# A transformer layer with adaptive normalisation: another lead-in to its pipeline of batches

## The chip, the cores and the metric

The kernel runs on one core of a Trainium2 chip. The metric is the device time of one execution in microseconds, as the median of three runs.

## The reference

All tensors are fp32. There are 16 batches of 128 tokens with 144 features, and 16 heads of 9 features.

```python
ada = jax.nn.silu(t_emb) @ w_ada + b_ada
shift_a, scale_a, gate_a, shift_f, scale_f, gate_f = jnp.split(ada, 6, axis=-1)
x = x + gate_a[:, None, :] * _attn(_modulate(_ln(x), shift_a, scale_a), w_qkv, b_qkv, w_proj, b_proj)
h = _modulate(_ln(x), shift_f, scale_f)
h = jax.nn.gelu(h @ w_fc1 + b_fc1, approximate=True) @ w_fc2 + b_fc2
return x + gate_f[:, None, :] * h
```

`_modulate(x, shift, scale)` is `x * (1 + scale) + shift`, with one shift and one scale per batch and feature, and `_attn` is softmax attention with its projections.

## The kernel before

Each engine has its own program, and semaphores order them. The 16 batches go in groups of two; the lead-in makes the adaptive vectors (`ada_product`), handles the first two groups, and then a loop of units `u` runs attention, each unit with the scores of batch `u + 2`, the exponents of `u + 1` and the values of `u`. The feed-forward part follows, by groups. Of 144 features 128 go through the main product; the 16 left over and the bias are a second product, in fp32 for the first group (`hlf`, `wf`) and as sums of bf16 parts for the others (`hl`, `wl`, whose parts GpSimd makes in `left_parts` and `weight_adds`). For these parts the shifts and scales of the 16 features are needed on every partition: they go through DRAM and come back broadcast (`bl`), and for groups 1 and 2 a product with `ones` makes them (`bl_first`). The order in which VectorE, TensorE and ScalarE take up the work of the first two groups sets when the loop begins; the products for the gates and for the second modulation stand in units 0 and 1 of the loop.

Of the kernel before, what the change touches and what calls it, by code (L numbers as in the profile page):

```python
# [14 lines left out]
HD = D // H  # L15
# [49 lines left out]
def build(nc, x, cond, w_main, w_left, w_few, w_fc2, w_ada, masks, out):  # L65
    ctx = ExitStack()
    with ctx:
# [12 lines left out]
        left_d = nc.dram_tensor("left_d", [B, 4 * LEFT], F32, kind="Internal").ap()  # L80
# [27 lines left out]
        bl = sb("bl", [P, B, 4 * LEFT])  # L108
        gates = sb("gates", [P, B, 2 * D])
        ones = sb("ones", [B, P])  # L110
        spread = sb("spread", [B, FIRST, 2 * LEFT])
        bl_first = sb("bl_first", [P, FIRST, 2 * LEFT])
# [18 lines left out]
        hlf = sb("hlf", [P, GT])  # L131
# [27 lines left out]
        left_out, bl_in, gate_out = sem("left_out"), sem("bl_in"), sem("gate_out")  # L159
# [6 lines left out]
        spread_ready, spread_done, first_ready = sem("spread_ready"), sem("spread_done"), sem("first_ready")  # L166
# [47 lines left out]
        def maxima_bank(b):  # L214
            return bank((2, 0)[b] if b < 2 else 6)[:, 0:N]
# [18 lines left out]

        @block.sync
        def _(sp):
# [4 lines left out]
            def left_rows_load(n, lo, hi):  # L243
                sp.dma_start(wlf[:, lo:hi], w_left[:, lo:hi]).then_inc(wl_in[n], 16)

            sp.dma_start(cs[:, :, :], cond).then_inc(cond_in, 16)
            x_load(0)
            sp.dma_start(wa[:, :, 0:2 * D], w_ada[:, :, 0:2 * D]).then_inc(wa_in[0], 16)
            sp.dma_start(wm[:, C_K:C_Q], w_main[:, C_K:C_Q]).then_inc(wk_in, 16)
            sp.dma_start(wf[0:2 * LEFT, :], w_few).then_inc(wf_in, 16)  # L250
            sp.dma_start(wm[:, C_Q:C_P], w_main[:, C_Q:C_P]).then_inc(wqv_in, 16)
            x_load(1)
            sp.dma_start(few[:, :], masks).then_inc(few_in, 16)
# [6 lines left out]
            left_rows_load(1, C_P, C_F)  # L260
            sp.dma_start(wm[:, C_P:C_F], w_main[:, C_P:C_F]).then_inc(wp_in, 16)
# [19 lines left out]
            sp.wait_ge(fourth_set, 1)  # L281
            fourth_heads(2)
            sp.wait_ge(gates_copied, 1)
            sp.dma_start(gate_d, gate_r[:, :]).then_inc(gate_out, 16)
            sp.wait_ge(gate_out, 16)
# [4 lines left out]

            gates_load(0, 0, 0, 4)
            gates_load(1, 0, 4, B)
# [23 lines left out]
        def _(pool):  # L316
            nc.gpsimd.memset(ident[:, :], 0.0).then_inc(ident_zero, 1)
# [5 lines left out]
            nc.gpsimd.memset(mhalf[:, :], -0.5).then_inc(ones_set, 1)  # L323
            nc.gpsimd.memset(zeros[:, :], 0.0).then_inc(ones_set, 1)
# [4 lines left out]
            nc.gpsimd.memset(vp[:, :, :].rearrange("p r w -> p (r w)"), 0.0).then_inc(slots_set, 1)  # L329
            pool.wait_ge(ones_set, 6)  # L330

            def rstd(g):
                c = slice(g * GB, (g + 1) * GB)
                pool.wait_ge(ve_ready, g + 1)
                nc.gpsimd.tensor_tensor(rs[:, c], ve[:, c], mhalf[:, 0:GB], ALU.pow).then_inc(rs_ready, 1)  # L335
# [8 lines left out]
            def left_parts(G):  # L344

                ph, g, p, n = G // GROUPS, G % GROUPS, G % RING, G - 1
                src, at_batch = (bl_first, g * GB - GB) if G <= FIRST // GB else (bl, g * GB)
                shift, scale = 2 * ph * LEFT, (2 * ph + 1) * LEFT
                sh = src[:, at_batch:at_batch + GB, shift:shift + LEFT]
# [7 lines left out]
                nc.gpsimd.tensor_tensor(lm[:, :, :], xn[:, p, :, P:D], src[:, at_batch:at_batch + GB, scale:scale + LEFT],  # L357
# [43 lines left out]
            rstd(0)  # L401
            rstd(1)
            pool.wait_ge(first_ready, 1)
            left_parts(1)
            rstd(2)
            for step in range(4):
                weight_adds(step)
            left_parts(2)
            pool.wait_ge(few_in, 16)
            nc.gpsimd.tensor_copy(k4[:, 2, :], few[:, 4 + PACK:5 + PACK].to_broadcast([P, GT])).then_inc(fourth_set, 1)  # L410

            for u in range(0, LAST_UNIT + 1):
                if u == 0:
                    rstd(3)
                if u == 1:
                    pool.wait_ge(bl_in, 16)
                    left_parts(3)
# [43 lines left out]
        def _(act):  # L461
            act.wait_ge(cond_in, 16)
            nc.scalar.activation(ce[:, :], cs[:, :], ACT.Exp, scale=-1.0).then_inc(silu_exp, 1)


            act.wait_ge(ada_done, 1)
            nc.scalar.activation(mod[:, 1, :], bank(3)[:, 0:B], ACT.Copy, bias=1.0).then_inc(mod_ready, 1)
            nc.scalar.activation(modl[:, 1, :], bank(3)[0:LEFT, B:2 * B], ACT.Copy, bias=1.0).then_inc(mod_ready, 1)

            def left_rows_copy(f, src):  # L470
                act.wait_ge(ada_done, f + 2)
# [18 lines left out]
            def modulate(G, src):  # L490
                ph, g, p = G // GROUPS, G % GROUPS, G % RING
                act.wait_ge(xt_done, G + 1)
                for b in range(GB):
# [3 lines left out]
                                         scale=mod[:, 2 * ph + 1, s:s + 1]).then_inc(ht_ready, 1)  # L497

# [24 lines left out]
            def keys_copy(g):  # L523
                act.wait_ge(b_done, g)
                if g == 1:
                    both_copy(g % RING, slice(0, GT), bank(4)[:, 0:GT], False).then_inc(both_copied, 1)
# [6 lines left out]
            def queries_copy(g):  # L533
                act.wait_ge(q_done, g)
                nc.scalar.activation(qt[:, g % RING, 0, :], bank(6 if g == 1 else 5)[:, 0:GT], ACT.Copy).then_inc(q_copied, 1)
# [7 lines left out]
            def first_copies(b, both, queries):  # L543

                act.wait_ge((b0_done, q0_done)[b], b + 1)
                both_copy(0, tok(b), both, b == 1).then_inc(both0_copied, 1)
                act.wait_ge(q0_done, b + 1)
                nc.scalar.activation(qt[:, 0, 0, tok(b)], queries, ACT.Copy).then_inc(q0_copied, 1)

            def gelu(g, c):  # L550
# [3 lines left out]
                if g >= 2:  # L554
# [3 lines left out]
            left_rows_copy(0, bank(0)[0:B])  # L558
# [4 lines left out]
            act.wait_ge(spread_done, 1)  # L563
            nc.scalar.activation(bl_first[:, :, :].rearrange("p b w -> p (b w)"), bank(0)[:, 0:FIRST * 2 * LEFT],
                                 ACT.Copy).then_inc(first_ready, 1)
# [12 lines left out]
            left_copy(2)  # L578

            for u in range(0, LAST_UNIT + 1):  # L580
# [51 lines left out]
        def _(dve):  # L632
            nc.vector.memset(warm[:, :], 1.0).then_inc(warm_set, 1)
            nc.vector.memset(ct[CBIAS:CBIAS + 1, 1, :], 1.0).then_inc(silu_ready, 1)
            nc.vector.memset(ones[:, :], 1.0).then_inc(set_by_dve, 1)
            nc.vector.memset(hlf[:, :], 0.0).then_inc(hlf_zero, 1)
            dve.wait_ge(hlf_zero, 1)
            nc.vector.memset(hlf[0:2 * LEFT, :], 1.0).then_inc(set_by_dve, 1)
            nc.vector.memset(wf[2 * LEFT:P // 2, :], 0.0).then_inc(set_by_dve, 1)
            nc.vector.memset(wf[P // 2:P, :], 0.0).then_inc(set_by_dve, 1)  # L640
# [5 lines left out]
            dve.wait_ge(silu_step, 2)  # L646
            nc.vector.tensor_tensor(ct[:, 0, :], cs[:, 0, :], ce[:, 0, :], ALU.mult).then_inc(silu_ready, 1)
            nc.vector.tensor_tensor(ct[0:CBIAS, 1, :], cs[0:CBIAS, 1, :], ce[0:CBIAS, 1, :], ALU.mult).then_inc(silu_ready, 1)

            def slots(r):  # L650
                v = vp[:, r, :].rearrange("p (j w) -> p j w", w=VSTEP)[:, :, 0:QUADS * TILE]
                return v.rearrange("p j (a x) -> p a j x", x=TILE)
# [16 lines left out]
            statistics(0)  # L669
# [12 lines left out]
            dve.wait_ge(rs_ready, 1)  # L682
            normalise(0)
            dve.wait_ge(ada_done, 1)
            nc.vector.tensor_copy(mod[:, 0, :], bank(2)[:, 0:B]).then_inc(mod_ready, 1)
            nc.vector.tensor_copy(modl[:, 0, :], bank(2)[0:LEFT, B:2 * B]).then_inc(mod_ready, 1)
# [618 lines left out]
```

## Time and profile before

| what | value |
|---|---|
| time, median of 3 (lowest to highest) | 155.69 us (155.26 to 155.84) |
| the profiled execution's own time | 156.13 us |
| its span | 154.1 us |
| TensorE busy (weight loads apart) | 145.9 us, 95% |
| VectorE / ScalarE / GpSimd busy | 98.8 / 91.6 / 82.6 us |
| the chain that ended last | TensorE 78%, VectorE 12%, issue, ScalarE and DMA 2% each |
| granted TensorE clock | 0.9 or more in all 40 slices |

The span is what the trace covers of the profiled execution. The chain is followed back from the last instruction, at each step to what released it; its shares say which engine the end waited for. Busy time off the chain can grow without moving the end.

### The profile page before, as it was taken

The numbers are of one execution on the slowest core, as the hardware profiler recorded it, in microseconds if no ns is written. First come the engines' busy times: TensorE is split into PE (matmuls) and PEld (weight loads), VectorE is DVE, ScalarE is ACT, GpSimd is POOL, SyncE is SP. The second block draws the span as 40 slices with busy tenths as digits, with TensorE's granted clock in tenths as the row PEclk, the third lists the DMA queues.
The fourth block names the chain that finished last, engine by engine and source line by source line (L and its number), as shares of the span: only waits on it lengthen the run. The fifth ranks groups of instructions, "written<-read, shape, count | busy, mean of one in ns | idle before, by whom it ended". The sixth has DMA issues, their size and how long they took to land.

```text
span 154.1 us, 4975 instructions
## 1 busy us (share of the span) xinstructions
PE 145.9 (95%) x1941; PEld 116.5 (76%) x1941; DVE 98.8 (64%) x290; ACT 91.6 (59%) x215; POOL 82.6 (54%) x238
## 2 busy tenths in 40 slices
PE   7988798999999999999999999999999999999992
PEld 2666566687877778788878887776799889888882
DVE  6579899478698698898788888863263443111102
ACT  3057975477888585496477568558942652562240
POOL 7107741744685973682780883647658777412110
PEclk9999999999999999999999999999999999999999
DMA  2892350004720049100100000000000111110111
GB/s 72 245 268 56 96 189 4 22 16 137 195 79 18 19 98 210 34 7 4 28 5 4 24 7 0 6 0 4 0 0 4 40 40 38 43 38 0 38 38 38
DMA packets 11832, 8.35 MB, mean 54 GB/s; under 512 B 1097, under 2 KB 11138, under 8 KB 11810
## 3 DMA queue, kind: packets, MB, share of 16 engines
q1 hardware_dynamic: 11810, 8.05, 19.6%
q8 instruction: 15, 0.25, 0.7%
q14 instruction: 7, 0.06, 0.1%
HBM read 6.23 MB, written 1.20 MB: 48 GB/s over the span
## 4 chain that ended last, share of the span: by engine, by line
PE 78%; DVE 12%; issue 2%; ACT 2%; DMA 2%; SPq 2%; ACTq 0%; DVEq 0%
PE upper L1224 13%; PE upper L926 9%; PE lower L917 8%; PE upper L907 7%; PE lower L977 6%; PE upper L898 6%; PE upper L977 5%; PE upper L867 3%; DVE nm L725 3%; PE upper L933 2%; PE lower L954 2%; DVE nm L731 2%; DMA k<-kt 2%; PE lower L943 2%; PE upper L910 2%
## 5 line engine op out<-in xcount | busy, mean ns | idle before, releaser
L506 ACT ACTIVATE ex<-lower 128x1024 f32<-128x1024 f32 x32 | 31.0, 1020 | 23.0 <-PE lower L917 23.0
L725 DVE TENSOR_REDUCE nm<-upper 128x4 f32<-128x512 f32 x32 | 20.6, 685 | 6.6 <-PE upper L910 6.6
L1224 PE MATMUL upper<-w,hg 128*128 128x144 f32 (+2 forms) x160 | 21.3, 286 | 0.0
L1224 PEld LDWEIGHTS upper<-w,hg 128*128 128x128 f32 (+2 forms) x160 | 20.2, 189 | 0.6
L731 DVE TENSOR_REDUCE nm<-upper 128x8 f32<-128x1024 f32 x16 | 19.4, 1215 | 0.0
L556 ACT ACTIVATE hg<-lower 128x256 f32<-128x256 f32 (+1 forms) x21 | 7.9, 382 | 16.9 <-PE lower L978 16.7
L926 PE MATMUL upper<-ex,vp 128*32 128x128 f32 x512 | 17.3, 276 | 0.4 <-DVE nm L725 0.4
L372 POOL TENSOR_TENSOR km<-kt,few 128x768 f32<-128x768 f32 x6 | 8.8, 1468 | 15.2 <-ACT kt L528 15.2
L907 PE MATMUL upper<-km,qt 32*128 32x384 f32 x128 | 14.8, 531 | 1.1 <-DVE qa L739 0.6
L835 DVE TENSOR_TENSOR fr<-upper,gates 128x144 f32<-128x144 f32 x16 | 4.7, 305 | 16.3 <-PE upper L1224 16.2
L926 PEld LDWEIGHTS upper<-ex,vp 128*32 128x32 f32 x512 | 13.0, 109 | 2.6 <-issue 0.9
L917 PE MATMUL lower<-qa,km 32*128 32x128 f32 x384 | 14.5, 276 | 0.0
L898 PE MATMUL upper<-ht,wm 128*128 128x256 f32 x42 | 13.5, 410 | 0.6 <-DVE nm L725 0.6
L495 ACT ACTIVATE ht<-lower,mod 128x128 f32<-128x128 f32 x32 | 12.9, 458 | 1.8 <-PE lower L893 1.3
L917 PEld LDWEIGHTS lower<-qa,km 32*128 32x128 f32 x384 | 12.6, 186 | 0.5 <-issue 0.5
L445 POOL TENSOR_TENSOR yo<-fr,x 128x144 f32<-128x144 f32 x14 | 6.7, 488 | 11.6 <-DVE fr L835 11.6
L977 PE MATMUL lower<-ht,wm 128*128 128x256 f32 (+1 forms) x42 | 12.3, 381 | 0.0
L977 PE MATMUL upper<-ht,wm 128*128 128x256 f32 (+1 forms) x38 | 11.5, 389 | 0.0
L335 POOL TENSOR_TENSOR rs<-ve,mhalf 128x2 f32<-128x2 f32 x8 | 5.6, 702 | 9.7 <-DVE ve L667 9.7
L392 POOL TENSOR_TENSOR x<-pr,xs 128x144 f32<-128x144 f32 x16 | 7.8, 490 | 3.3 <-DVE pr L761 3.3
L761 DVE TENSOR_TENSOR pr<-upper,gates 128x144 f32<-128x144 f32 x16 | 4.9, 306 | 7.3 <-PE upper L934 7.3
L910 PEld LDWEIGHTS upper<-k,qt 32*128 32x128 f32 x128 | 7.0, 185 | 3.3
(161 smaller groups left out, 337.0 us busy)
## 6 DMA issues: line engine op xcount, KB each, us to landing
gates<-gate_d SPq DMA_DIRECT2D x1, 1152.0 KB, 7.4
out_x<-yo SPq DMA_DIRECT2D x7, 144.0 KB, 1.9
gates<-gate_d SPq DMA_DIRECT2D x1, 864.0 KB, 6.3
xs<-in_x SPq DMA_DIRECT2D x4, 144.0 KB, 2.6
xs<-in_x SPq DMA_DIRECT2D x2, 288.0 KB, 5.7
bl<-left_d SPq DMA_DIRECT2D x1, 512.0 KB, 4.9
qt<-kt SPq DMA_DIRECT2D x6, 64.0 KB
k<-kt SPq DMA_DIRECT2D x24, 9.0 KB
```

The lines of the kernel that those rows point to most:

```text
L372: nc.gpsimd.tensor_tensor(km[:, p, :, :], kt[:, p, 0:1, :].to_broadcast([P, PACK, GT]), few[:, 2:2 + PACK, None].to_broadcast([P, PACK, GT ...
L495: nc.scalar.activation(ht[:, p, b * N:(b + 1) * N], src[:, b * N:(b + 1) * N], ACT.Identity, bias=mod[:, 2 * ph, s:s + 1], scale=mod[:, 2 ...
L506: nc.scalar.activation(ex[:, b % 2, 2 * i:2 * i + 2, :], lower[:, 2 * i:2 * i + 2, :], ACT.Exp, scale=SCALE).then_inc(ex_ready, 1)
L725: nc.vector.tensor_reduce(nm[:, r, TILE * j + MROW:TILE * j + MROW + 4], bank(4 + j).rearrange("p (h m) -> p h m", h=4), AX.X, ALU.max, ne ...
L731: nc.vector.tensor_reduce(nm[:, r, 2 * TILE:4 * TILE].rearrange("p (j w) -> p j w", w=TILE)[:, :, MROW:MROW + 4], upper[:, 2:4, :].rearran ...
L898: nc.tensor.matmul(dst, wm[:, w], ht[:, p, :], start=True, stop=False)
L907: nc.tensor.matmul(bank(4 + j)[:, 0:PACK * N].rearrange("p (a m) -> p a m", a=PACK), qt[rows(j), g % RING, 0, t], km[rows(j), g % RING, :, ...
L910: nc.tensor.matmul(bank(4 + j)[:, PACK * N:4 * N], qt[rows(j), g % RING, 1, t], key_of(g, PACK, j, t), start=True, stop=True).then_inc(p1_ ...
L917: mm = nc.tensor.matmul(bank(j)[:, a * N:(a + 1) * N], key_of(g, a, j, t), qa[rows(j), b % 2, a // PACK, :], start=True, stop=True)
L926: mm = nc.tensor.matmul(bank(4)[rows(a), (j // 3) * N:(j // 3 + 1) * N], vp[:, b % VRING, col + a * TILE:col + (a + 1) * TILE], ex[:, b % ...
L977: nc.tensor.matmul(dst, wm[:, w], ht[:, p, :], start=True, stop=False)
L1224: mm = nc.tensor.matmul(bank(6 + b)[:, 0:D], hg[0:n, g % 2, c, b * N:(b + 1) * N], w2[0:n, c, :], start=(c == 0), stop=(c == NCH - 1))
```

## The change

The first two batches are normalised, transposed and modulated one by one, with keys ahead of the other chunks. The second group's leftover features go through fp32 as the first group's do, so its bf16 parts and `bl_first` go away. GpSimd normalises groups 1 and 2, makes the products of the SiLU and clears `wf`, and ScalarE issues the first load of `w_ada`. The broadcast rows make their way through DRAM in two parts. The gates' products and those of the second modulation move out of the loop's units 0 and 1 into the lead-in, with their copies on ScalarE. Some statistics and memsets of VectorE stand elsewhere or on GpSimd, and the weights' last casts come later.

```diff
...
+            x_load(0)
             sp.dma_start(cs[:, :, :], cond).then_inc(cond_in, 16)
-            x_load(0)
-            sp.dma_start(wa[:, :, 0:2 * D], w_ada[:, :, 0:2 * D]).then_inc(wa_in[0], 16)
...
+            sp.dma_start(wa[:, :, 2 * D:6 * D], w_ada[:, :, 2 * D:6 * D]).then_inc(wa_in[1], 16)
             x_load(2)
             left_rows_load(0, 0, C_P)
-            sp.dma_start(wa[:, :, 2 * D:6 * D], w_ada[:, :, 2 * D:6 * D]).then_inc(wa_in[1], 16)
             x_load(3)
+            left_rows_out(0)
             x_load(4)
             x_load(5)
...
-            sp.wait_ge(rows_ready, 4)
-            sp.dma_start(left_d, left_r[:, :]).then_inc(left_out, 16)
-            sp.wait_ge(left_out, 16)
-            sp.dma_start(bl[:, :, :], bass.AP(tensor=left_d.tensor, offset=left_d.offset,
-                         ap=[[0, P], [1, B * 4 * LEFT]])).then_inc(bl_in, 16)
+            left_rows_out(1)
+            sp.wait_ge(gates_copied, 1)
+            sp.dma_start(gate_d, gate_r[:, :]).then_inc(gate_out, 16)
             left_rows_load(2, C_F, WCOLS)
+            left_rows_in(1)
...
+            pool.wait_ge(silu_step, 2)
+            nc.gpsimd.tensor_tensor(ct[:, 0, :], cs[:, 0, :], ce[:, 0, :], ALU.mult).then_inc(silu_ready, 1)
+            nc.gpsimd.tensor_tensor(ct[0:CBIAS, 1, :], cs[0:CBIAS, 1, :], ce[0:CBIAS, 1, :], ALU.mult).then_inc(silu_ready, 1)
...
+            for b in range(GB):
+                pool.wait_ge(ve_first, b + 1)
+                nc.gpsimd.tensor_tensor(rs[:, b:b + 1], ve[:, b:b + 1], mhalf[:, 0:1], ALU.pow).then_inc(rs_first, 1)
             nc.gpsimd.memset(zeros[:, :], 0.0).then_inc(ones_set, 1)
...
+            pool.wait_ge(slots_set, 1)
+            for r in range(VRING):
+                nc.gpsimd.memset(slots(r)[:, :, :, HD], 1.0).then_inc(slots_set, 1)
...
+            def normalise_first(g):
+                for b in range(g * GB, (g + 1) * GB):
+                    pool.wait_ge(rs_ready, g)
+                    ins = nc.gpsimd.tensor_scalar(xn[:, g, b % GB, :], xs[:, b, :], mv[:, b, 0:1], rs[:, b:b + 1],
+                                                  ALU.subtract, ALU.mult)
+                ins.then_inc(xn_ready, 1)
...
-            rstd(0)
             rstd(1)
-            pool.wait_ge(first_ready, 1)
-            left_parts(1)
+            normalise_first(1)
+            weight_adds(0)
+            weight_adds(1)
             rstd(2)
-            for step in range(4):
-                weight_adds(step)
+            normalise_first(2)
+            pool.wait_ge(bl_in[0], 16)
             left_parts(2)
+            weight_adds(2)
+            weight_adds(3)
             pool.wait_ge(few_in, 16)
...
+            act.dma_start(wa[:, :, 0:2 * D], w_ada[:, :, 0:2 * D]).then_inc(wa_in[0], 16)
...
             act.wait_ge(mod_ready, 4)
+            modulate_first(0, bank(1)[:, 0:N])
+            left_rows_copy(0, bank(0)[0:B, 448:448 + 2 * LEFT])
+            modulate_first(1, bank(2)[:, 0:N])
             act.wait_ge(few_in, 16)
-            modulate(0, bank(1))
             first_copies(0, bank(6)[:, 0:N], bank(7)[:, 0:N])
...
             weight_casts(1)
-            first_copies(1, bank(3)[:, 0:N], bank(3)[:, N:2 * N])
-            left_rows_copy(1, bank(0)[0:B, P:P + 2 * LEFT])
+            first_copies(1, bank(3)[:, 0:N], bank(0)[:, 0:N])
+            act.wait_ge(gates_done, 1)
+            nc.scalar.activation(gate_r[:, :], bank(0)[0:B, N:N + 2 * D], ACT.Copy).then_inc(gates_copied, 1)
+            left_rows_copy(1, bank(0)[0:B, 416:416 + 2 * LEFT])
             modulate(1, bank(1))
-            left_copy(1)
+            act.wait_ge(hlf_zero, 2)
+            left_first(1, bank(2)[0:LEFT, 0:GT])
+            act.wait_ge(f1_mod_done, 1)
+            for q in range(2):
+                nc.scalar.activation(mod[:, 2 + q, :], bank(3)[:, 3 * N + q * B:3 * N + (q + 1) * B], ACT.Copy,
+                                     bias=float(q)).then_inc(mod_ready, 1)
             weight_casts(2)
-            weight_casts(3)
             exponents(0)
+            queries_copy(1)
             keys_copy(1)
-            queries_copy(1)
             modulate(2, bank(1))
             left_copy(2)
...
-                if u == 0:
-                    act.wait_ge(gates_done, 1)
-                    nc.scalar.activation(gate_r[:, :], bank(7)[0:B, 0:2 * D], ACT.Copy).then_inc(gates_copied, 1)
-                if u == 1:
-                    act.wait_ge(f1_mod_done, 1)
-                    for q in range(2):
-                        nc.scalar.activation(mod[:, 2 + q, :], bank(7)[:, q * B:(q + 1) * B], ACT.Copy, bias=float(q))\
-                            .then_inc(mod_ready, 1)
-                    act.wait_ge(mod_ready, 6)
...
+            nc.vector.memset(hg[96:97, :, NCH - 1, :], 1.0).then_inc(set_by_dve, 1)
...
-            statistics(0)
+
+            dve.wait_ge(x_in[0], 16)
+            for b in range(GB):
+                nc.vector.bn_stats(st[:, b, :], xs[:, b, :]).then_inc(stat_step, 1)
+                dve.wait_ge(stat_step, b + 1)
+                nc.vector.bn_aggr(mv[:, b, :], st[:, b, :]).then_inc(mv_ready, 1)
+                dve.wait_ge(mv_ready, b + 1)
+                nc.vector.tensor_scalar(ve[:, b:b + 1], mv[:, b, 1:2], EPS, None, ALU.add).then_inc(ve_first, 1)
...
-            dve.wait_ge(rs_ready, 1)
-            normalise(0)
...
             keys_first(0, tok(0), bank(6)[:, 0:N])
-            mask_first(0, bank(5))
             statistics(1)
-            statistics(2)
-            dve.wait_ge(rs_ready, 2)
-            normalise(1)
 
...
             row_maxima(0, lambda: mask_first(1, bank(2)))
             add_maxima(0)
-            dve.wait_ge(rs_ready, 3)
-            normalise(2)
+            statistics(2)
             row_maxima(1)
             dve.wait_ge(k_done, 1)
-            nc.vector.tensor_tensor(km[:, 1, :, :], bank(5)[:, None, 0:GT].to_broadcast([P, PACK, GT]),
+            nc.vector.tensor_tensor(km[:, 1, :, :], bank(4)[:, None, 0:GT].to_broadcast([P, PACK, GT]),
                                     few[:, 2:2 + PACK, None].to_broadcast([P, PACK, GT]), ALU.mult).then_inc(km1_ready, 1)
             add_maxima(1)
-            keys_first(1, slice(0, GT), bank(4)[:, 0:GT])
-            nc.vector.memset(hg[96:97, :, NCH - 1, :], 1.0).then_inc(set_by_dve, 1)
-            dve.wait_ge(slots_set, 1)
-            for r in range(VRING):
-                nc.vector.memset(slots(r)[:, :, :, HD], 1.0).then_inc(set_by_dve, 1)
+            keys_first(1, slice(0, GT), bank(6)[:, 0:GT])
+            dve.wait_ge(slots_set, 1 + VRING)
             values_copy(0)
-            statistics(3)
 
             for u in range(0, LAST_UNIT + 1):
                 if is_batch(u + 2):
                     row_maxima(u + 2)
+                if u == 0:
+                    statistics(3)
                 if u in (1, 3, 5, 6):
...
-            keep_warm(12)
+            keep_warm(8)
...
+                left, w = (hlf[:, b * N:(b + 1) * N], wf[:, C_V:C_P]) if b < FIRST else (hl[:, p, t], wl[:, C_V:C_P])
                 nc.tensor.matmul(bank(2)[:, 0:D], ht[:, p, t], wm[:, C_V:C_P], start=True, stop=False)
...
-            def first_chunk(b, col, dst, signal):
-                w = slice(col, col + P)
-                nc.tensor.matmul(dst, wm[:, w], ht[:, 0, tok(b)], start=True, stop=False)
-                nc.tensor.matmul(dst, wf[:, w], hlf[:, tok(b)], start=False, stop=True).then_inc(signal, 1)
+            def first_chunk(lo, hi, col, dst, signal):
+
+                w, p, t = slice(col, col + P), lo // GB, slice(lo % GB * N, lo % GB * N + (hi - lo) * N)
+                nc.tensor.matmul(dst, wm[:, w], ht[:, p, t], start=True, stop=False)
+                nc.tensor.matmul(dst, wf[:, w], hlf[:, lo * N:hi * N], start=False, stop=True).then_inc(signal, 1)
...
             pe.wait_ge(consts, 2)
-            pe.wait_ge(ones_set, 6)
+            pe.wait_ge(xn_first, 1)
+            nc.tensor.transpose(bank(1)[:, 0:N], xn[:, 0, 0, 0:P], ident[:, :])
+            nc.tensor.transpose(bank(4)[0:LEFT, 0:N], xn[:, 0, 0, P:D], ident[:, :]).then_inc(xt_first, 1)
+            keep_warm(1)
             pe.wait_ge(xn_ready, 1)
-            for b in range(GB):
-                nc.tensor.transpose(bank(1)[:, b * N:(b + 1) * N], xn[:, 0, b, 0:P], ident[:, :])
-                mm = nc.tensor.transpose(bank(4)[0:LEFT, b * N:(b + 1) * N], xn[:, 0, b, P:D], ident[:, :])
-            mm.then_inc(xt_done, 1)
-            keep_warm(2)
+            pe.wait_ge(mod_ready, 4)
+            nc.tensor.transpose(bank(2)[:, 0:N], xn[:, 0, 1, 0:P], ident[:, :])
+            nc.tensor.transpose(bank(3)[0:LEFT, 0:N], xn[:, 0, 1, P:D], ident[:, :]).then_inc(xt_done, 1)
...
-            first_chunk(1, C_K, bank(2)[:, 0:N], k0_done)
-            first_chunk(1, C_B, bank(3)[:, 0:N], b0_done)
-            first_chunk(1, C_Q, bank(3)[:, N:2 * N], q0_done)
-            pe.wait_ge(first_ready, 1)
+            pe.wait_ge(rows_ready, 2)
+            first_chunk(1, 2, C_K, bank(2)[:, 0:N], k0_done)
+            first_chunk(1, 2, C_Q, bank(0)[:, 0:N], q0_done)
+            first_chunk(1, 2, C_B, bank(3)[:, 0:N], b0_done)
             pe.wait_ge(wa_in[1], 16)
-            ada_product(bank(0)[0:B, P:P + 2 * LEFT], 0, 0, False, (slice(None), slice(3, 5), slice(P, D))).then_inc(ada_done, 1)
-            turn(1, bank(1)[:, 0:GT], bank(1)[0:LROWS, GT:GT + GT // 2].bitcast(BF16))
+            pe.wait_ge(q0_copied, 2)
+            ada_product(bank(0)[0:B, N:N + 2 * D], 0, 0, False, (slice(None), slice(2, 6, 3), slice(None)))
+            ada_product(bank(0)[0:B, 416:416 + 2 * LEFT], 0, 0, False, (slice(None), slice(3, 5), slice(P, D)))\
+                .then_inc(gates_done, 1)
+            pe.wait_ge(xn_ready, 2)
+            for b in range(GB):
+                nc.tensor.transpose(bank(1)[:, b * N:(b + 1) * N], xn[:, 1, b, 0:P], ident[:, :])
+            pe.wait_ge(km0_ready, 2)
+            for b in range(GB):
+                mm = nc.tensor.transpose(bank(2)[0:LEFT, b * N:(b + 1) * N], xn[:, 1, b, P:D], ident[:, :])
+            mm.then_inc(xt_done, 1)
             pe.wait_ge(max_ready, 3)
-            pe.wait_ge(km0_ready, 2)
+            pe.wait_ge(gates_copied, 1)
+            pe.wait_ge(rows_ready, 4)
             turn_maxima(0)
-
-            pe.wait_ge(km0_ready, 2)
             pe.wait_ge(both0_copied, 2)
-            pe.wait_ge(q0_copied, 2)
+            for q in range(2):
+                mm = ada_product(bank(3)[:, 3 * N + q * B:3 * N + (q + 1) * B], (3 + q) * D, P)
+            mm.then_inc(f1_mod_done, 1)
             scores_q(1)
             pe.wait_ge(qa_ready, 1)
-            pe.wait_ge(first_ready, 1)
-            pe.wait_ge(rows_ready, 4)
             pe.wait_ge(ht_ready, 2 * GB)
-            pe.wait_ge(hl_ready, 1)
+            pe.wait_ge(hlf_ready, 2 * GB)
+            pe.wait_ge(mod_ready, 6)
             scores_k(0)
-            pe.wait_ge(wl_ready, 1)
+            pe.wait_ge(max_ready, 4)
+            first_chunk(2, 4, C_K, bank(4)[:, 0:GT], k_done)
             pe.wait_ge(max_ready, 5)
-            chunk(1, C_K, bank(5)[:, 0:GT], k_done)
-            chunk(1, C_B, bank(4)[:, 0:GT], b_done)
+            first_chunk(2, 4, C_Q, bank(5)[:, 0:GT], q_done)
             pe.wait_ge(max_ready, 6)
             pe.wait_ge(ex_ready, 1)
             turn_maxima(1)
-            pe.wait_ge(wl_ready, 2)
-            chunk(1, C_Q, bank(6)[:, 0:GT], q_done)
+            first_chunk(2, 4, C_B, bank(6)[:, 0:GT], b_done)
+            pe.wait_ge(set_by_dve, 1)
+            pe.wait_ge(ones_set, 6)
+            pe.wait_ge(ex_ready, 2)
             turn(2, bank(1)[:, 0:GT], bank(1)[0:LROWS, GT:GT + GT // 2].bitcast(BF16))
-            pe.wait_ge(ex_ready, 2)
             value_rows(0)
 
             for u in range(0, LAST_UNIT + 1):
...
-                if u == 0:
-                    after_maxima(u, 3)
-                    ada_product(bank(7)[0:B, 0:2 * D], 0, 0, False, (slice(None), slice(2, 6, 3), slice(None)))\
-                        .then_inc(gates_done, 1)
-                if u == 1:
-                    after_maxima(u, 3)
-                    for q in range(2):
-                        mm = ada_product(bank(7)[:, q * B:(q + 1) * B], (3 + q) * D, P)
-                    mm.then_inc(f1_mod_done, 1)
                 if is_batch(u - 2):
...
```

## Rows read from the trace of the kernel before

**Rows 1.** Chain of waits, the start: start us, us, engine and line, instructions.

```profile
...
1.05 5.09 PE upper L867 x12
...
```

**Rows 2.** Chain of waits, VectorE's normalising and clearing in the lead-in.

```profile
...
12.29 0.59 DVE xn L678 x2
...
16.52 0.72 DVE xn L678 x2
...
21.96 0.48 DVE hg L785
...
```

**Rows 3.** Chain of waits, units 0 and 1: adaptive products, leftover products of the value rows.

```profile
...
27.06 1.07 PE upper L874 x4
...
28.86 0.24 PE lower L955 x2
...
32.83 0.92 PE upper L874 x8
...
34.87 0.06 PE lower L955
...
```

More of the change, by code:

```diff
@@ L107, in build @@
         gate_r = sb("gate_r", [B, 2 * D])
-        bl = sb("bl", [P, B, 4 * LEFT])
+        bl = [sb(f"bl{f}", [P, B, 2 * LEFT]) for f in range(2)]
         gates = sb("gates", [P, B, 2 * D])
-        ones = sb("ones", [B, P])
-        spread = sb("spread", [B, FIRST, 2 * LEFT])
-        bl_first = sb("bl_first", [P, FIRST, 2 * LEFT])
         xs = sb("xs", [P, B, D])
@@ L130, in build @@
         hl = sb("hl", [LROWS, RING, GT], BF16)
-        hlf = sb("hlf", [P, GT])
+        hlf = sb("hlf", [P, FIRST * N])
         qt = sb("qt", [P, RING, 2, GT])
@@ L158, in build @@
         x_in = [sem(f"x_in{i}") for i in range(len(LOADS))]
-        left_out, bl_in, gate_out = sem("left_out"), sem("bl_in"), sem("gate_out")
+        left_out, bl_in, gate_out = [sem(f"left_out{f}") for f in range(2)], [sem(f"bl_in{f}") for f in range(2)], sem("gate_out")
         gates_in = [sem("gates_in0"), sem("gates_in1"), sem("gates_in2")]
@@ L165, in build @@
             "silu_exp", "silu_step", "silu_ready", "ada_done", "mod_ready", "rows_ready"))
-        spread_ready, spread_done, first_ready = sem("spread_ready"), sem("spread_done"), sem("first_ready")
+        wf_zero, xt_first, xn_first, ve_first, rs_first = (sem(n) for n in (
+            "wf_zero", "xt_first", "xn_first", "ve_first", "rs_first"))
         f1_mod_done, gates_done, gates_copied = sem("f1_mod_done"), sem("gates_done"), sem("gates_copied")
@@ L233, in rows, with slots @@
             return slice(TILE * j, TILE * (j + 1))
+        def slots(r):
+            v = vp[:, r, :].rearrange("p (j w) -> p j w", w=VSTEP)[:, :, 0:QUADS * TILE]
+            return v.rearrange("p j (a x) -> p a j x", x=TILE)
         @block.sync
@@ L244, in left_rows_load, with left_rows_out, left_rows_in @@
                 sp.dma_start(wlf[:, lo:hi], w_left[:, lo:hi]).then_inc(wl_in[n], 16)
+            def left_rows_out(f):
+                sp.wait_ge(rows_ready, 2 * f + 2)
+                sp.dma_start(left_d[f], left_r[:, 2 * f * LEFT:2 * (f + 1) * LEFT]).then_inc(left_out[f], 16)
+            def left_rows_in(f):
+                src = left_d[f]
+                sp.wait_ge(left_out[f], 16)
+                sp.dma_start(bl[f][:, :, :], bass.AP(tensor=src.tensor, offset=src.offset,
+                             ap=[[0, P], [1, B * 2 * LEFT]])).then_inc(bl_in[f], 16)
+            x_load(0)
             sp.dma_start(cs[:, :, :], cond).then_inc(cond_in, 16)
-            x_load(0)
-            sp.dma_start(wa[:, :, 0:2 * D], w_ada[:, :, 0:2 * D]).then_inc(wa_in[0], 16)
             sp.dma_start(wm[:, C_K:C_Q], w_main[:, C_K:C_Q]).then_inc(wk_in, 16)
+            sp.wait_ge(wf_zero, 1)
             sp.dma_start(wf[0:2 * LEFT, :], w_few).then_inc(wf_in, 16)
+            sp.dma_start(few[:, :], masks).then_inc(few_in, 16)
             sp.dma_start(wm[:, C_Q:C_P], w_main[:, C_Q:C_P]).then_inc(wqv_in, 16)
             x_load(1)
-            sp.dma_start(few[:, :], masks).then_inc(few_in, 16)
+            sp.dma_start(wa[:, :, 2 * D:6 * D], w_ada[:, :, 2 * D:6 * D]).then_inc(wa_in[1], 16)
             x_load(2)
             left_rows_load(0, 0, C_P)
-            sp.dma_start(wa[:, :, 2 * D:6 * D], w_ada[:, :, 2 * D:6 * D]).then_inc(wa_in[1], 16)
             x_load(3)
+            left_rows_out(0)
             x_load(4)
@@ L289, in gates_load @@
                              ap=[[0, P], [2 * D, hi - lo], [1, D]])).then_inc(gates_in[i], 16)
+            sp.wait_ge(gate_out, 16)
             gates_load(0, 0, 0, 4)
+            sp.wait_ge(fourth_set, 1)
+            fourth_heads(2)
             gates_load(1, 0, 4, B)
@@ L316, in _ @@
         def _(pool):
+            nc.gpsimd.memset(wf[:, :], 0.0).then_inc(wf_zero, 1)
             nc.gpsimd.memset(ident[:, :], 0.0).then_inc(ident_zero, 1)
@@ L344, in left_parts @@
             def left_parts(G):
[L346 to L349, printed above, removed]
+                ph, g, p, n = G // GROUPS, G % GROUPS, G % RING, G - 2
+                src = bl[ph][:, g * GB:(g + 1) * GB]
+                sh = src[:, :, 0:LEFT]
                 L = lt[:, p, :, 0:SPLIT_ROWS].rearrange("p b (r w) -> p b r w", w=LEFT)
@@ L497, in modulate, with modulate_first, left_first @@
                                          scale=mod[:, 2 * ph + 1, s:s + 1]).then_inc(ht_ready, 1)
+            def modulate_first(b, src):
+                act.wait_ge((xt_first, xt_done)[b], 1)
+                nc.scalar.activation(ht[:, 0, tok(b)], src, ACT.Identity, bias=mod[:, 0, b:b + 1],
+                                     scale=mod[:, 1, b:b + 1]).then_inc(ht_ready, 1)
+            def left_first(G, src):
+                for b in range(G * GB, (G + 1) * GB):
+                    nc.scalar.activation(hlf[0:LEFT, b * N:(b + 1) * N], src[:, tok(b)], ACT.Identity,
+                                         bias=modl[:, 0, b:b + 1], scale=modl[:, 1, b:b + 1]).then_inc(hlf_ready, 1)
             def left_copy(G):
@@ L634, in _ @@
             nc.vector.memset(ct[CBIAS:CBIAS + 1, 1, :], 1.0).then_inc(silu_ready, 1)
-            nc.vector.memset(ones[:, :], 1.0).then_inc(set_by_dve, 1)
             nc.vector.memset(hlf[:, :], 0.0).then_inc(hlf_zero, 1)
             dve.wait_ge(hlf_zero, 1)
-            nc.vector.memset(hlf[0:2 * LEFT, :], 1.0).then_inc(set_by_dve, 1)
-            nc.vector.memset(wf[2 * LEFT:P // 2, :], 0.0).then_inc(set_by_dve, 1)
-            nc.vector.memset(wf[P // 2:P, :], 0.0).then_inc(set_by_dve, 1)
+            nc.vector.memset(hlf[0:2 * LEFT, :], 1.0).then_inc(hlf_zero, 1)
+            nc.vector.memset(hg[96:97, :, NCH - 1, :], 1.0).then_inc(set_by_dve, 1)
             dve.wait_ge(silu_exp, 1)
@@ L801, in _ @@
                     if G < GROUPS:
-                        dve.wait_ge(rs_ready, G + 1)
+                        dve.wait_ge(rs_ready, G)
                     else:
@@ L908, in scores_q @@
                                      qt[rows(j), g % RING, 0, t], km[rows(j), g % RING, :, t], start=True, stop=True)
+                if fourth:
+                    fourth()
                 for j in range(QUADS):
@@ L980, in _, with fourth_of_first @@
             pe.wait_ge(consts, 2)
-            pe.wait_ge(ones_set, 6)
+            pe.wait_ge(xn_first, 1)
+            nc.tensor.transpose(bank(1)[:, 0:N], xn[:, 0, 0, 0:P], ident[:, :])
+            nc.tensor.transpose(bank(4)[0:LEFT, 0:N], xn[:, 0, 0, P:D], ident[:, :]).then_inc(xt_first, 1)
+            keep_warm(1)
             pe.wait_ge(xn_ready, 1)
-            for b in range(GB):
-                nc.tensor.transpose(bank(1)[:, b * N:(b + 1) * N], xn[:, 0, b, 0:P], ident[:, :])
-                mm = nc.tensor.transpose(bank(4)[0:LEFT, b * N:(b + 1) * N], xn[:, 0, b, P:D], ident[:, :])
-            mm.then_inc(xt_done, 1)
-            keep_warm(2)
+            pe.wait_ge(mod_ready, 4)
+            nc.tensor.transpose(bank(2)[:, 0:N], xn[:, 0, 1, 0:P], ident[:, :])
+            nc.tensor.transpose(bank(3)[0:LEFT, 0:N], xn[:, 0, 1, P:D], ident[:, :]).then_inc(xt_done, 1)
             pe.wait_ge(wk_in, 16)
             pe.wait_ge(wf_in, 16)
-            pe.wait_ge(set_by_dve, 4)
+            pe.wait_ge(hlf_zero, 2)
             pe.wait_ge(ht_ready, 1)
             pe.wait_ge(hlf_ready, 1)
-            first_chunk(0, C_B, bank(6)[:, 0:N], b0_done)
-            first_chunk(0, C_K, bank(5)[:, 0:N], k0_done)
+            first_chunk(0, 1, C_K, bank(5)[:, 0:N], k0_done)
             pe.wait_ge(wqv_in, 16)
-            first_chunk(0, C_Q, bank(7)[:, 0:N], q0_done)
-            pe.wait_ge(spread_ready, 1)
-            pe.wait_ge(set_by_dve, 1)
-            nc.tensor.matmul(bank(0)[:, 0:FIRST * 2 * LEFT], ones[:, :], spread[:, :, :].rearrange("b f w -> b (f w)"),
-                             start=True, stop=True).then_inc(spread_done, 1)
+            first_chunk(0, 1, C_Q, bank(7)[:, 0:N], q0_done)
+            first_chunk(0, 1, C_B, bank(6)[:, 0:N], b0_done)
+            def fourth_of_first():
+                pe.wait_ge(both0_copied, 1)
+                pe.wait_ge(fourth_keys, 1)
             pe.wait_ge(km0_ready, 1)
-            pe.wait_ge(both0_copied, 1)
-            pe.wait_ge(fourth_keys, 1)
             pe.wait_ge(q0_copied, 1)
+            fourth_of_first()
             scores_q(0)
@@ L1015, in _ @@
+            pe.wait_ge(km0_ready, 2)
+            for b in range(GB):
+                mm = nc.tensor.transpose(bank(2)[0:LEFT, b * N:(b + 1) * N], xn[:, 1, b, P:D], ident[:, :])
+            mm.then_inc(xt_done, 1)
             pe.wait_ge(max_ready, 3)
-            pe.wait_ge(km0_ready, 2)
+            pe.wait_ge(gates_copied, 1)
+            pe.wait_ge(rows_ready, 4)
             turn_maxima(0)
-            pe.wait_ge(km0_ready, 2)
             pe.wait_ge(both0_copied, 2)
-            pe.wait_ge(q0_copied, 2)
+            for q in range(2):
+                mm = ada_product(bank(3)[:, 3 * N + q * B:3 * N + (q + 1) * B], (3 + q) * D, P)
@@ L1099, in _ @@
                     if u == 0:
+                        pe.wait_ge(wl_ready, 1)
                         pe.wait_ge(ht_ready, GB * (g + 1))
-                        pe.wait_ge(hl_ready, g)
+                        pe.wait_ge(hl_ready, g - 1)
                     after_maxima(u, 2)
@@ L1107, in _ @@
                     after_maxima(u, 2)
+                    if u == 1:
+                        pe.wait_ge(wl_ready, 2)
                     chunk(g, C_Q, bank(5)[:, 0:GT], q_done)
```

86 lines of the change are left out of this document (33 added, 53 removed).

## The prediction

> Where the change acts, two engines bound the kernel in turn. The start hangs on twelve warming products of TensorE, 5.09 us of the chain [rows 1]. From about 10 to 24 us the chain is nearly all VectorE, and from 24.7 to 41 us all TensorE, so what leaves TensorE in units 0 and 1 shortens the kernel one for one.
>
> Removed from that TensorE stretch are the products for the gates and for the second modulation, 1.07 + 0.92 = 1.99 us [rows 3]. Added to it are the value rows of batches 2 and 3: their leftover product in fp32 takes 0.24 us in place of 0.06, so 2 x 0.18 = 0.36 us [rows 3]. The loop alone gives back 1.6 us.
>
> In the lead-in VectorE loses two normalisings and a memset, 0.59 + 0.72 + 0.48 = 1.8 us of its chain [rows 2], and four fewer warming products free 1.7 us [rows 1], of which about 1 us counts, because the SiLU and the weights are ready only shortly before. But the adaptive products (1.99 us) now stand ahead of the first maxima's transposition and the second scores, and three chunks of group 1 gain an fp32 product each, about 0.18 x 256/144 = 0.32 us more, 1 us in all. ScalarE gets the copies of the gates and the second modulation between them. So I expect TensorE and ScalarE to take over the bound there and eat most of the 2.8 us: the loop begins only about 0.6 us earlier.
>
> The sum: 155.7 - 1.6 - 0.6 = 153.5 us.
>
> The strongest way to the other side: the new lead-in becomes a serial chain, scores, product, ScalarE's copy, transposition, scores, with the weight casts ahead of the copies, and values of unit 0 begin 2 us later than before; then the 1.6 us are lost and the time is 156.1 us.
>
> I predict 153.5 us, 151.7 to 155.4 us in 8 cases of 10. Chances: faster by over 0.5% 0.73, within 0.5% 0.15, slower by over 0.5% 0.12.

## The result and the profile after

The changed kernel is slower.

| | before | after |
|---|---|---|
| time, median of 5 (lowest to highest) | 155.35 us (155.16 to 155.84) | 160.72 us (160.21 to 162.72) |
| ratio after to before | | 1.0351, 95% interval 1.0277 to 1.0425 |
| the profiled execution / its span | 156.13 / 154.1 us | 162.72 / 160.7 us |

A median counts all executions, a ratio only those within 1.5% of the fastest of their kernel. The profiled execution of after is the longest of its five; the readings below hold for the shape of the loss, and the sizes are taken from the runs of the experiments.

The page of after: busy time of TensorE, its busy tenths and granted clock in 40 slices, and the shares of the chain by engine.

```profile
PE 150.9 (94%) x1939; PEld 121.5 (76%) x1939; DVE 99.1 (62%) x276; ACT 92.1 (57%) x217; POOL 85.9 (53%) x243
...
PE   7797999949999899999999999999999999999993
...
PEclk9999999978999999999999999999999999999999
...
PE 78%; DVE 6%; ACT 5%; POOL 5%; DMA 2%; issue 2%; SPq 0%; POOLq 0%
```

TensorE does about the same instructions and is busy 5.0 us longer than before (145.9 us). One slice has fallen to 4 tenths, and the granted clock falls in that slice and the next. VectorE's share of the chain has halved, ScalarE's has grown from 2 to 5%, and GpSimd is new in it.

The chain of waits of after, with the lines that answer to the groups shown of before: start us, us, engine and line, instructions.

```profile
1.23 2.92 DMA cs<-in_cond
...
5.53 2.66 PE lower L898 x20
...
10.39 0.43 PE upper L999 x2
...
13.44 1.66 PE upper L933 x8
...
22.46 1.69 POOL xn L357 x2
...
29.53 1.13 DVE nm L757
...
30.69 0.52 DVE st L685 x2
31.21 0.23 DVE mv L693 x2
...
31.46 0.18 DVE ve L695
...
31.71 0.72 POOL rs L364
...
32.45 1.91 DVE xn L713 x2
34.36 0.34 DVE qa L765
...
34.84 1.66 PE upper L933 x8
...
41.51 0.25 PE lower L983 x2
```

Lines of the chain of before to set beside these: the adaptive products, a product of 128 columns, the values of unit 0, the scores of batch 4.

```profile
6.14 1.42 PE lower L874 x20
...
9.44 0.24 PE upper L970 x2
...
24.69 1.08 PE upper L926 x32
...
34.94 0.86 PE upper L907 x8
```

Four things are to be seen.

- The warming products [rows 1] have left the chain. A load (`cs`), the SiLU and the adaptive products stand there instead, and these 20 instructions take 2.66 us, against 1.42 us in the chain of before. A product of 128 columns (L999) takes 0.43 us against 0.24 us, and the first scores (L933) 1.66 us against 0.93 us. In this execution TensorE works at half its rate from 5.53 us to about 17.3 us.
- VectorE's normalising of group 2 [rows 2] is GpSimd's now, and takes 1.69 us in place of 0.72 us.
- The adaptive products have left units 0 and 1, and the value rows of batch 2 take the fp32 product's 0.25 us, both as forecast [rows 3].
- In unit 0 there is a new chain: the maxima of batch 2, the statistics of group 3 (the fourth group, since they are numbered from 0), GpSimd's power, a normalising of 1.91 us, the maxima's sum (`qa`), and then the scores of batch 3. Before, these statistics stood ahead of the maxima.

The granted clock and the busy time by stretch in after: us, the stretch's length, busy us (instructions) of each engine, then granted clock, DMA share and GB/s.

```profile
6.00:12.00 6.00, 6.00 (x35) 4.98 (x36) 4.19 (x9) 1.63 (x9) 2.90 (x11) 1.00 0.71 184
...
32.00:34.80 2.80, 0.44 (x4) 0.22 (x2) 2.35 (x4) 0.96 (x4) 2.27 (x3) 0.92 0.13 33
34.80:40.00 5.20, 5.16 (x84) 4.11 (x84) 3.64 (x10) 1.67 (x2) 2.49 (x10) 0.72 0.46 127
```

Between 32.0 and 34.8 us TensorE is busy for 0.44 us, and behind that wait the granted clock falls to 0.72 over 5.2 us: part of that stretch ran at the lower of its two levels, 1.2 GHz, and the scores of batch 3 take 1.66 us. In the first stretch the column reads 1.00, although every product there takes twice its time. There the durations tell the clock and the column does not. The values of unit 0 began at 29.08 us, against 24.69 us before; their row of the timeline (start us, us, instruction):

```profile
29.08 1.08 PE L954 MATMUL upper<-ex,vp 128*32 128x128 f32 x32
```

### The profile page after: what moved, and what is told of

Its sections match the earlier page's. It is cut to its first block, busy times and chain, and to the rows that moved or that the text cites. A ratio compares the mean times of both kernels' runs of the same rounds, so it can differ in the third digit from the quotient of the medians.

```text
span 160.7 us, 4968 instructions
## 1 busy us (share of the span) xinstructions
PE 150.9 (94%) x1939; PEld 121.5 (76%) x1939; DVE 99.1 (62%) x276; ACT 92.1 (57%) x217; POOL 85.9 (53%) x243
## 4 chain that ended last, share of the span: by engine, by line
PE 78%; DVE 6%; ACT 5%; POOL 5%; DMA 2%; issue 2%; SPq 0%; POOLq 0%
PE upper L1253 12%; PE upper L933 9%; PE lower L945 8%; PE upper L954 8%; PE lower L1006 6%; PE upper L1006 5%; PE upper L924 5%; PE upper L961 3%; PE lower L982 3%; ACT ex L547 2%; PE upper L938 2%; PE lower L916 2%; DMA cs<-in_cond 2%; PE lower L971 2%; PE lower L898 2%
## 5 line engine op out<-in xcount | busy, mean ns | idle before, releaser
L933 PE MATMUL upper<-km,qt 32*128 32x384 f32 x128 | 16.3, 580 | 4.0 <-DVE qa L765 2.8
L954 PE MATMUL upper<-ex,vp 128*32 128x128 f32 x512 | 17.3, 276 | 0.0
L945 PEld LDWEIGHTS lower<-qa,km 32*128 32x128 f32 x384 | 13.2, 195 | 0.3 <-issue 0.3
L526 ACT ACTIVATE ht<-lower,mod 128x128 f32<-128x128 f32 x30 | 12.1, 458 | 1.1 <-PE lower L919 1.1
L924 PE MATMUL upper<-ht,wm 128*128 128x256 f32 x36 | 11.7, 413 | 0.0
L933 PEld LDWEIGHTS upper<-km,qt 32*128 32x128 f32 x128 | 5.7, 198 | 6.9 <-issue 5.9
L364 POOL TENSOR_TENSOR rs<-ve,mhalf 128x2 f32<-128x2 f32 x7 | 4.9, 705 | 10.8 <-DVE ve L695 10.8
L938 PEld LDWEIGHTS upper<-k,qt 32*128 32x128 f32 x128 | 7.7, 203 | 3.9 <-issue 1.0
```

What stands on the lines that cost most here:

```text
L526: nc.scalar.activation(ht[:, p, b * N:(b + 1) * N], src[:, b * N:(b + 1) * N], ACT.Identity, bias=mod[:, 2 * ph, s:s + 1], scale=mod[:, 2 ...
L924: nc.tensor.matmul(dst, wm[:, w], ht[:, p, :], start=True, stop=False)
L933: nc.tensor.matmul(bank(4 + j)[:, 0:PACK * N].rearrange("p (a m) -> p a m", a=PACK), qt[rows(j), g % RING, 0, t], km[rows(j), g % RING, :, ...
L938: nc.tensor.matmul(bank(4 + j)[:, PACK * N:4 * N], qt[rows(j), g % RING, 1, t], key_of(g, PACK, j, t), start=True, stop=True).then_inc(p1_ ...
L945: mm = nc.tensor.matmul(bank(j)[:, a * N:(a + 1) * N], key_of(g, a, j, t), qa[rows(j), b % 2, a // PACK, :], start=True, stop=True)
L954: mm = nc.tensor.matmul(bank(4)[rows(a), (j // 3) * N:(j // 3 + 1) * N], vp[:, b % VRING, col + a * TILE:col + (a + 1) * TILE], ex[:, b % ...
```

## The experiments

All are timed against the kernel before on the same chip (median 155.88 us for the first four, 155.83 us for the last two).

### Twelve warming products again

```diff
-            keep_warm(8)
+            keep_warm(12)
```

> The changed kernel with twelve warming products ahead of the first adaptive products, as before, in place of eight; nothing else differs. Theory A (TensorE's clock at the start): with eight, TensorE stood idle 0.9 us at 4.63 us and its products then took twice as long as before up to about 17.3 us (the first adaptive products 2.66 us against 1.42 us); with twelve the idle time is gone, these products run at full speed, the first adaptive products start 0.6 us later, and the kernel gains about 3 us: 157.5 us. Theory B (the waits of units 0 and 1 for GpSimd and VectorE set the loss, and the slow start is hidden in front of them): it moves less than 1 us, 160 us or more.

Measured: 158.75 us, ratio 1.0147 (1.0088 to 1.0207). The chain of its profiled execution (157.19 us):

```profile
9.47 0.22 PE upper L999 x2
...
11.50 0.93 PE upper L933 x8
...
28.73 1.90 DVE xn L713 x2
```

The products are back at 0.22 us, and the scores of batch 0 end at 12.65 us in place of 15.52 us. The wait in unit 0 is unchanged; the timeline row of the scores of batch 3 (start us, us, instruction, in brackets the idle time before it and its releaser):

```profile
31.11 0.93 PE L933 MATMUL upper<-km,qt 32*128 32x384 f32 x8 [2.40 <-DVE qa L765]
```

By the ratios 2.0 points of 3.5% of loss are gone, about 3.2 us; the medians differ by 2.0 us, and the 157.5 us that A expected were not reached. Theory A holds for that part, and B, under which less than 1 us would have moved, does not.

### The fourth group's statistics back ahead of the maxima

```diff
             values_copy(0)
+            statistics(3)
...
                     row_maxima(u + 2)
-                if u == 0:
-                    statistics(3)
```

> The changed kernel with the statistics of the fourth group put back to where they stood before, ahead of the row maxima of batch 2 and not behind them. Theory C (a wait in unit 0): behind the maxima they make VectorE wait for GpSimd's power, a normalising of 1.91 us and the row maxima's sum follow only then, TensorE stands idle 2.4 us and falls to half its clock after it; put back, they cost VectorE about 0.95 us ahead and free 3 us and the clock behind, so the kernel gains 2 to 3 us: about 158 us. Theory A alone (the start's clock is all of the loss): under 0.7 us of difference.

Measured: 158.89 us, ratio 1.0098 (1.0046 to 1.0149), with single executions from 156.67 to 160.96 us. By the ratio 2.5 points are gone, but it rests on four executions of 156.67 to 158.89 us; the seven together lie 1.7% above the kernel before on average, so that the size is loose. The wait has left the chain. The start is still slow in the profiled execution (156.96 us), in another form than in after: the adaptive products run at the full rate (from 5.42 us, and the next product begins at 7.03 us), and the products of 0.43 us stand between 9.37 and 11.95 us, behind 1.03 us in which TensorE waits for VectorE's normalising of batch 1. Theory C holds; A as the only cause is out.

### Both

> The changed kernel with both: twelve warming products, and the statistics of the fourth group ahead of the row maxima of batch 2. If A and C are two separate losses they add up to the whole loss and more: 154 to 155.5 us, at or under the kernel before. If one hides the other, the gain is that of the larger alone, 157 to 158 us. If the GpSimd chain that makes the third group's parts (21.6 to 26.2 us in the changed kernel) is a third loss, about 156.5 us is left.

Measured: 156.0 us, ratio 1.0011 (0.9977 to 1.0044). The two edits take away the whole loss, and the time is that of the kernel before; it lies between the 154 to 155.5 us expected of two separate losses and the 156.5 us expected of a third one. The two single gains, 2.0 and 2.5 points, overlap, since together they give 3.4. The gain that was forecast is not there either. The chain of waits of this kernel from the third group's parts to the scores of batch 4:

```profile
19.02 1.69 POOL xn L357 x2
...
23.68 0.91 PE upper L932 x8
...
25.71 1.08 PE upper L953 x32
...
28.79 1.47 POOL km L400
...
33.41 0.26 POOL lt L395
...
33.71 0.32 PE lower L918 x2
...
34.91 0.86 PE upper L932 x8
```

The scores of batch 3 stand between them in its timeline:

```profile
29.03 0.93 PE L932 MATMUL upper<-km,qt 32*128 32x384 f32 x8
```

The values of unit 0 (L953) begin at 25.71 us, 1.02 us later than before, and the scores of batch 4 at 34.91 us, against 34.94 us before. The loop took back 1.05 us in units 0 and 1, and the lead-in had spent as much; 0.64 us of that is there at the scores of batch 0 already, which begin at 11.79 us against 11.15 us before. In unit 1 TensorE waits for GpSimd's masked keys and parts (28.79 to 33.67 us), where the second modulation's products stood.

### The kernel before with eight warming products

```diff
-            keep_warm(12)
+            keep_warm(8)
```

> The kernel before with eight warming products in place of twelve; nothing else differs. Theory A: TensorE is idle for about 1 us between the warming and the adaptive products, the products of the first 10 us or so take twice as long, and the kernel is 2 to 4 us slower, 157.5 to 159.5 us. Theory B or C alone: no loss, at most 1 us of gain (154.5 to 155.5 us).

Measured: 157.69 us, ratio 1.0104 (1.0068 to 1.014). That edit alone makes the old kernel about 1.6 us slower by the ratio, which is A's direction and a little under its 2 to 4 us; the median is at the lower end of its range. B and C forecast no loss. Its profiled execution was one of the shortest (156.15 us), and shows a fall by the granted clock itself. First its stretch from 8 to 12 us, then a pair of products there from the chain.

```profile
8.00:12.00 4.00, 3.59 (x19) 3.35 (x22) 3.25 (x15) 1.38 (x6) 0.49 (x1) 0.57 1.03 254
```

```profile
9.20 0.43 PE upper L970 x2
```

At a granted clock of 0.57 the product takes 0.43 us: the duration that after shows from 5.53 to 17.3 us. It was not what A had described, though: TensorE waited 0.46 us for the weights ahead of the adaptive products, and these ran at the full rate. Seven of the ten executions took 157.31 to 158.33 us at a mean granted clock of 1.0, and three, this one among them, 156.14 to 156.6 us at 0.989. None of the seven was profiled, so what slowed them is not shown; a start at the lower rate that the column misses, as in after, would fit.

### The third group's (group 2's) statistics early as well

On the kernel with both:

```diff
             statistics(1)
+            statistics(2)
...
             add_maxima(0)
-            statistics(2)
```

> Twelve warming products and the fourth group's statistics early, as in the run with both, and besides the third group's statistics moved from behind the first maxima's sum to ahead of the first row maxima, where VectorE waits for TensorE. Theory D (a GpSimd chain holds the loop's begin: power 0.72, normalising 1.69, parts 1.9 us, and TensorE's transposition of group 2, ahead of the scores of batch 2, waits for them): the chain starts about 5 us earlier, the scores of batch 2 begin at about 22.6 us in place of 23.66 us, the kernel gains about 1 us on the run with both: 155 us. Rival: the loop's begin is held by TensorE's own fp32 chunks and adaptive products, and the kernel stays within 0.3 us of the run with both, 156 us.

Measured: 156.11 us, ratio 1.0015 (0.9986 to 1.0043). No gain in the median. The profiled execution (157.24 us) had the slow clock at the start (granted 0.72 from 6 to 12 us), so its starting times can't be set beside those of the kernel with both; its chain ahead of the scores of batch 2 can be read:

```profile
23.30 0.45 PE upper L998 x2
...
23.77 0.49 DVE k L737
...
24.27 0.50 DVE k L737
...
24.91 0.93 PE upper L932 x8
```

GpSimd is gone from it, and the scores come no sooner relative to the work ahead of them (11.87 us behind the first scores, 11.89 us in the kernel with both): TensorE's last fp32 chunk of group 1 and VectorE's copy of its keys hold them. Theory D fell, and its rival held: GpSimd was merely the last to finish of two that finish together.

### The fourth group's (group 3's) parts in unit 0

On top of that:

```diff
                 if u == 0:
                     rstd(3)
-                if u == 1:
                     left_parts(3)
```

> The same, and GpSimd makes the fourth group's parts in unit 0, ahead of the masked keys, in place of unit 1. Theory E (in unit 1 TensorE now waits for GpSimd's masked keys and parts where the second modulation's products stood, so that their 0.92 us gain is lost): the transposition of group 3 comes 0.5 us earlier or more, and the kernel gains 0.4 to 0.8 us on the run without it: about 154.4 us. Rival: the exponents or VectorE hold unit 1 all the same; no difference over 0.2 us, or a loss, since the masked keys come later.

Measured: 155.87 us, ratio 0.9995 (0.9962 to 1.0027). The chain of its unit 1:

```profile
30.18 0.88 PE upper L931 x8
...
32.26 1.93 ACT ex L546 x2
...
35.67 0.86 PE upper L931 x8
```

From the scores of batch 3 to those of batch 4 it is 5.49 us here and 5.88 us in the kernel with both (29.03 to 34.91 us), so GpSimd did hold unit 1, as E says, for about 0.4 us; now ScalarE's exponents of batch 2 hold it. The medians of the two kernels with and without this edit can't be told apart. In the executions whose mean granted clock was 1.0 the times were 155.16 to 155.81 us without it and 154.96 to 155.44 us with it, six each; that is a hint and no verdict.

## Why the prediction was wrong

It said 153.5 us and faster with a chance of 0.73; the change made the kernel 3.5% slower, 160.72 us.

**The main cause is two things that the change did besides its purpose.** With eight warming products in place of twelve, TensorE stood idle for 0.9 us ahead of the adaptive products in the profiled execution and then worked at half its rate from 5.5 to 17.3 us. And with the statistics of the fourth group (group 3) behind the maxima of batch 2, unit 0 got a serial chain that left TensorE without work for 2.4 us, after which the granted clock fell again (0.72 over the next 5.2 us). With both put back and all else of the change kept, the kernel took 156.0 us, a ratio of 1.0011 (0.9977 to 1.0044) to the kernel before. With the warming products alone put back the ratio was 1.0147, with the statistics alone 1.0098, so that the two overlap and their single sizes are loose.

**"Four fewer warming products free 1.7 us, of which about 1 us counts."** This step failed in sign: put back in the changed kernel, the four products gained 2.0 points of 3.5% of loss. The prediction read the warming products as a delay, because they stood on the chain with 5.09 us; what they bought, the full rate of all that follows, stands in no row of their own. It shows in the row behind them: the adaptive products took 1.42 us behind twelve in the kernel before and 2.66 us behind eight in after. That the loss comes with the count and not the rest of the change is shown by the kernel before with eight: it lost 1.0% (0.68 to 1.4%). How it comes varies: with the statistics alone put back, and in the old kernel with eight, the profiled executions ran the adaptive products at the full rate and fell to the lower one only at 8 to 9 us, until about 12 us. Idle time ahead of the adaptive products and the count changed together (0.9 us in after, 0.79 us and 0.46 us in those two), and which of them sets the rate was not tried apart. In the old kernel with eight the adaptive products did begin about 1 us earlier (5.10 us against 6.14 us), and it lost all the same. In the changed kernel they could not start 1 us earlier. They wait for the SiLU there, and its input now landed so late that the exponential began at 4.17 us in place of 2.46 us, and they began 0.6 us earlier. The load of that input now stands behind the one of `x`, with the weights on ScalarE's queue beside it; that this is why it landed late was not tried. The Trainium skill says of the array, on its page "TensorE: Matmul & The Clock Gate" in "Part 1: The HAM clock gate", that the lower rate is the default state and that activity releases it, at a moment that varies from run to run. The traces agree: the twelve warming products of the kernel before take 0.42 us each, and one of the same form behind them 0.21 us in the kernel with both causes mended; and behind eight the adaptive products ran at half rate in one profile and at the full rate in two others.

**The statistics that moved behind the maxima** stood in the diff and not in the prediction. It counted what left VectorE ahead of the loop and not what waits for it: the normalising of group 3 comes ahead of the maxima's sum in VectorE's order, and needs those statistics and GpSimd's power. The chain there was 0.52 + 0.23 + 0.18 us of statistics, 0.72 us of power, 1.91 us of normalising. The normalising itself took 0.61 us before, and again with the statistics put back; in after it coincides with GpSimd's masked keys and weight sums. To take a microsecond off VectorE's order ahead of the loop cost 2.4 us of TensorE inside it.

**"The loop begins only about 0.6 us earlier."** The values of unit 0 began at 29.08 us against 24.69 us. With the two causes mended they began at 25.71 us, still 1.0 us later than before: the term was wrong by 1.6 us even without them. The prediction saw what was added ahead of the loop, the gates' and second modulation's products (1.99 us) and three fp32 chunks (1 us), and set it against 2.8 us of gain; the 0.6 us follow from no sum of these terms, which nearly cancel. Of the gain, the 1 us of the warming products was not there, and 1.8 us of VectorE became VectorE's idle time, since TensorE's chain took over (VectorE is busy 4.13 us between 12 and 18 us with the two causes mended, and 5.54 us before). Who holds the begin was tried: with the third group's (group 2's) statistics made earlier besides, so that GpSimd's chain no longer holds it, the time stayed at 156.11 us, and the chain ahead of the scores runs through TensorE's chunks and VectorE's copy of the keys.

**"The loop alone gives back 1.6 us."** The mechanism was right and the size off: from the values of unit 0 to the scores of batch 4 it was 10.25 us before and 9.20 us with the two causes mended, 1.05 us less. The gates' products in unit 0 came off; those of the second modulation, 0.92 us in unit 1, did not, since GpSimd's masked keys and parts and ScalarE's exponents end at about that time. With GpSimd's bf16 parts of the fourth group made one unit earlier the scores of batch 4 came 0.4 us sooner behind those of batch 3, the exponents became the wait, and the time was 155.87 us, no gain that can be told from noise. So the gain of the loop and the loss ahead of it cancel, which is why the mended kernel has the time of the old one.

**The rival that the prediction named** was a serial lead-in of scores, ScalarE's copies and transpositions that starts the loop 2 us late, 156.1 us. Its direction was right and its mechanism was not the one behind the loss, which came from the clock and from VectorE's order in unit 0. With the two causes mended ScalarE's copies do stand on the chain (14.51 to 16.37 us), but TensorE is idle for only 0.18 us between them and the transposition of the first maxima; that this kernel's 156.0 us lies beside the rival's 156.1 us is chance.

## What to carry to other kernels

A warming product on the chain is not a delay to be cut by its length: compare the duration of the same product behind it, with and without the warming, and time several executions, since the rate behind it varies. When work is moved behind an instruction in an engine's order, follow it to whatever consumes it and see what stands behind that consumer in the same order. And what is taken off a bound engine in one stage pays only until the next engine's wait: here 1.99 us left TensorE in units 0 and 1, 1.05 us came off, and as much had been added ahead of them.

## What the runs showed of the hardware that was not expected

**The granted clock does not show a start at the lower rate.** In after it reads 1.00 from 6 to 12 us, where products of 128 columns take 0.43 us; in the old kernel with eight warming products it reads 0.57 from 8 to 12 us beside the same 0.43 us. The Trainium skill warns on the page "TensorE: Matmul & The Clock Gate", in "Seeing it yourself", that the recorded clock events of this chip have been seen to be unreliable. These two traces agree with that; durations of a known product are the better reading. The kernel before shows it as well: its twelve warming products take 5.09 us, 0.42 us each, under a column of 1.00.

**Twelve warming products do not always suffice either.** With twelve put back, the fourth group's statistics back ahead of the maxima and the third group's made early, four executions with a mean granted clock of 0.989 took 156.51 to 157.3 us, and six with 1.0 took 155.16 to 155.81 us. The kernel before stayed within 154.96 to 156.84 us beside them. The count has a rival here that the traces show and no run tried alone: TensorE's idle time ahead of the second batch's transposition, where it waits for VectorE's normalising. First the row of a profiled execution at 0.989 (157.24 us), then that of the kernel with the warming products alone put back, at 1.0 (start us, us, instruction, in brackets the idle time before it and its releaser):

```profile
8.89 0.48 PE L1015 MATMUL lower<-ident,xn 128*128 128x128 f32 x1 [1.03 <-DVE xn L719]
```

```profile
8.72 0.33 PE L1016 MATMUL lower<-ident,xn 128*128 128x128 f32 x1 [0.34 <-DVE xn L719]
```

In the three profiles of the new lead-in in which the column falls to 0.5 from about 9 to 12 us, one with eight warming products and two with twelve, TensorE had just been idle there for 0.89 to 1.03 us; in the two that kept the full rate, both with twelve, it had been for 0.34 us and not at all. The count is not out of it, though: the old kernel idles 0.41 us at about that place with eight warming products and with twelve, and in the profiles it fell only with eight.

**A normalising of VectorE takes up to five times as long beside GpSimd.** The writers of the normalised rows in after, from 6 to 36 us: line, engine, operation and count, then the shortest, median and longest duration in ns and the first and last start in us.

```profile
L357 POOL TENSOR_SCALAR xn<-xs,mv,rs x4: 845/848/852, 14.7 to 23.3; 128x144 f32<-128x144 f32 x4
L719 DVE TENSOR_SCALAR xn<-xs,mv,rs x2: 354/1128/1903, 6.3 to 6.9; 128x144 f32<-128x144 f32 x2
...
L713 DVE TENSOR_SCALAR xn<-xs,mv,rs x2: 497/994/1490, 32.5 to 33.9; 128x144 f32<-128x144 f32 x2
```

Before, the same operation took 344 to 537 ns. The one of 1.90 us runs from 6.87 us on, beside GpSimd's clearing of `nm` and `vp` (0.31 and 1.49 us, 6.94 to 8.68 us), and the one of 1.49 us beside its masked keys. The Trainium skill's "GPSIMD Engine Reference", "Specifications", says that GpSimd's interfaces to SBUF are shared with VectorE and that some VectorE instructions contend for them; these durations agree, but no run here took the clearing away to price it alone. In every profile of the new lead-in the first of the two rows L719 takes 0.35 us and the second 1.90 us. On GpSimd the same rows cost 0.85 us each, 2.4 times VectorE's 0.35 us.
